# Edge targets narrowed to int16 once in the table stage of a graph layer, and loaded as int16 in the message stage

**Profiler page.** One profiled execution on the slowest core, in us unless ns is written; L12 is line 12 of the kernel. 1 busy time (PEld: TensorE's weight loads), 2 busy tenths in 40 slices (PEclk: granted clock), 3 DMA queues, 4 the chain that ended last, 5 costly groups with the idle time before them and its releaser, 6 DMA issues. The chain is left out here.

```text
span 3639.1 us, 63262 instructions
## 1 busy us (share of the span) xinstructions
PE 2508.6 (69%) x12504; PEld 1816.1 (50%) x12504; DVE 2373.6 (65%) x9742; ACT 1524.8 (42%) x4803; POOL 1694.2 (47%) x1700
## 2 busy tenths in 40 slices
PE   8546666666666665666666666666666589999998
PEld 6434444444444444444444444444444456666666
DVE  6356666766766766766766766666766655556665
ACT  5334444444444444444444444444544321222221
POOL 0366666666666666666666666666666100000000
PEclk9867776776777777776777677676767799999999
DMA  6644444444444444444444444444444211111110
GB/s 200 206 133 147 146 145 143 148 144 144 147 147 143 148 146 144 146 147 144 146 147 144 146 146 145 146 147 144 145 147 144 72 51 41 35 35 35 38 44 32
DMA packets 237334, 454.58 MB, mean 125 GB/s; under 512 B 58037, under 2 KB 167697, under 8 KB 237137
## 3 DMA queue, kind: packets, MB, share of 16 engines
q0 software_dynamic: 80544, 229.59, 23.5%
q1 hardware_dynamic: 155386, 222.20, 17.7%
q10 hardware_dynamic: 1207, 1.09, 0.1%
HBM read 409.72 MB, written 43.00 MB: 124 GB/s over the span
## 5 line engine op out<-in xcount | busy, mean ns | idle before, releaser
L623 POOL DMA_INDIRECT rows<-table,idx x1666 | 1680.3, 1009 | 1031.2 <-issue 477.1
L716 PE MATMUL bank<-msg,oh 128*128 128x260 f32 x3332 | 1167.2, 520 | 43.5 <-issue 30.3
L716 PEld LDWEIGHTS bank<-msg,oh 128*128 128x128 f32 x3332 | 855.7, 265 | 230.6 <-issue 34.3
L918 ACT ACTIVATE msg<-rows,we 128x65 f32<-128x65 f32 x1904 | 478.5, 333 | 0.4
L1175 DVE TENSOR_TENSOR msg<-rows,bank 128x520 f32<-128x520 f32 x595 | 377.2, 686 | 1.1 <-ACT carry L938 0.9
L723 PE MATMUL bank<-last_p,oh_b 128*128 128x15 bf16 x1666 | 63.2, 174 | 434.4 <-DVE last_p L1213 97.3
L809 PE MATMUL bank<-rows,msg 128*128 128x256 f32 x1536 | 340.6, 378 | 0.0
L796 PE MATMUL bank<-rows 128*128 128x512 f32 x768 | 335.5, 594 | 4.4 <-DMA rows<-in_L_ffn_W 4.4
L809 PEld LDWEIGHTS bank<-rows,msg 128*128 128x128 f32 x1536 | 288.4, 189 | 51.4 <-issue 10.6
L736 PE MATMUL bank<-ident,lastmax 70*128 70x70 f32 x240 | 74.6, 408 | 337.2 <-DVE lastmax L1253 327.4
L723 PEld LDWEIGHTS bank<-last_p,oh_b 128*128 128x128 bf16 x1666 | 52.6, 102 | 506.9 <-issue 182.0
(11 more groups left out here) (199 smaller groups left out, 3556.4 us busy)
## 6 DMA issues: line engine op xcount, KB each, us to landing
dst_b<-in_dst SPq DMA_DIRECT2D x122, 896.0 KB
rows<-table,idx POOLq DMA_INDIRECT x1666
tab_w<-table SPq DMA_DIRECT2D x121, 134.5 KB
x_w<-in_x_rows SPq DMA_DIRECT2D x121, 128.0 KB
x_mid<-x_o SPq DMA_DIRECT2D x119, 128.0 KB
table<-msg SPq DMA_DIRECT2D x50, 269.0 KB, 3.0
rows<-x_mid SPq DMA_DIRECT2D x26, 512.0 KB, 3.7
msg<-in_x_rows SPq DMA_DIRECT2D x51, 256.0 KB, 3.1
```

The costliest lines, as they stand in the source:

```text
L623: pool.indirect_dma_start(rows[:, slot, t, :], None, table, bass.IndirectOffsetOnAxis(ap=idx[slot][:, t:t + 1], axis=0), bounds_check=None ...
L716: mm = pe.matmul(psA, oh[:, of, t, :], msg[:, of, t, :], start=(t == 0), stop=(t == TILES - 1))
L918: ins = act.activation(head_cols(msg[:, s, t, :])[:, h, :], head_cols(rows[:, at.slot(), t, 0:HC1])[:, h, :], ACT.Copy, scale=we[:, t, h:h ...
```

**Old kernel.**

| | before |
|---|---|
| median of 3 runs | 3642.16 us (3640.92 to 3642.37) |
| the profiled execution | 3640.8 us, span 3639.1 us |
| PE busy | 2508.6 us (69%) |
| VectorE (DVE) busy | 2373.6 us (65%) |
| ScalarE (ACT) busy | 1524.8 us (42%) |
| GpSimd (POOL) busy | 1694.2 us (47%) |
| mean granted TensorE clock | 0.773 of full |
| DMA | 454.58 MB, mean 125 GB/s |
| stages | table to about 130 us, messages to about 2880 us, feed-forward to the end |

**Task.**

```python
# N = 12500 rows of 256, E = 212500 edges (src, dst int32, sorted by dst), H = 4 heads of C = 64
def gnn(x, src, dst, W, att_src, att_dst, bias, gamma, beta):
    h = (x @ W).reshape(n, H, C)
    a_src = jnp.einsum('nhc,hc->nh', h, att_src)
    a_dst = jnp.einsum('nhc,hc->nh', h, att_dst)
    alpha = jax.nn.leaky_relu(a_src[src] + a_dst[dst], 0.2)
    amax = jax.ops.segment_max(alpha, dst, num_segments=n)
    alpha = jnp.exp(alpha - amax[dst])
    asum = jax.ops.segment_sum(alpha, dst, num_segments=n)
    alpha = alpha / (asum[dst] + 1e-16)
    out = jax.ops.segment_sum(alpha[:, :, None] * h[src], dst, num_segments=n)
    return jax.nn.relu(layer_norm(out.reshape(n, H * C) + bias) * gamma + beta)

x = x + gnn(_layernorm(x), src, dst, ...)
x = x + ffn(_layernorm(x), ...)      # 256 -> 512 -> 256, gelu, two of eight experts
```

**Modification.** The targets are read once as int32 at the start of the table stage, limited to 32767 and narrowed to int16 by GpSimd (the padding value 1 << 20 becomes 32767, above every node number), and stored to a new tensor in HBM, `dst16`, after 36 of the 50 pairs. The two loads of every message step, `dst_s` and `dst_b`, read from it into tiles of int16. The comparisons are the same instructions on the narrower tiles. The buffers of the narrowing lie in the ring of gathered rows, which is unused until then.

```diff
@@ -21,6 +21,7 @@
 
 F32 = mybir.dt.float32
 BF16 = mybir.dt.bfloat16
+I16 = mybir.dt.int16
 I32 = mybir.dt.int32
 U32 = mybir.dt.uint32
 ALU = mybir.AluOpType
@@ -36,6 +37,7 @@
 RING = 4
 ROWS_RING = 4
 PAIR_RING = 4
+TOP16 = (1 << 15) - 1
 NEG_SLOPE, LN_EPS, DEN_EPS = 0.2, 1e-5, 1e-16
 ROOT_SEED = 1597463007.0
 BIG = 1e30
@@ -130,6 +132,7 @@
     SHIFT, HAS = HC1, HC1 + H
     AW = HAS + 1
     SCHED = 256
+    assert N + 2 * P <= TOP16
     assert STEPS + 8 <= SCHED and SR <= P and D == H * C
     QB = GROUP // P
     PAIRS = BLOCKS // 2
@@ -149,6 +152,7 @@
 
         bank = [ctx.enter_context(nc.psum_tensor(f"bank{i}", [P, 512], F32)) for i in range(8)]
         table = nc.dram_tensor("table", [BLOCKS * P, TW], F32, kind="Internal").ap()
+        dst16 = nc.dram_tensor("dst16", [chunks * CHUNK], I16, kind="Internal").ap()
         x_mid = nc.dram_tensor("x_mid", [XO_ROWS, D], F32, kind="Internal").ap()
 
 
@@ -184,8 +188,8 @@
 
         spare = sb("spare", [1, TILES], I32)
         idx = [sb(f"idx{i}", [P, TILES], I32) for i in range(RING)]
-        dst_s = sb("dst_s", [SR, 2, P], I32)
-        dst_b = sb("dst_b", [P, 2, CHUNK], I32)
+        dst_s = sb("dst_s", [SR, 2, P], I16)
+        dst_b = sb("dst_b", [P, 2, CHUNK], I16)
         tab_w = sb("tab_w", [P, RING, TW])
         x_w = sb("x_w", [P, RING, D])
         rows = sb("rows", [P, RING, TILES, TW])
@@ -273,6 +277,9 @@
         fxn = part(flat_msg, 2 * TILES * HC1 - 2 * QB * D, 2, QB, D)
         assert 2 * TILES * HC1 - 2 * QB * D >= max(TILES * HC1, 2 * KF * GROUP)
         slot_size, n_w = TILES * TW, 2 * KD * F
+        EP = chunks * TILES
+        wide = flat_rows[:, 0:EP].bitcast(I32)
+        narrow = flat_rows[:, EP:2 * EP].bitcast(I16)[:, 0:EP]
         fx = part(flat_rows, 0, 3, QB, D)
         w1_sb = part(flat_rows, slot_size, 2, KD, F)
         w2_sb = part(flat_rows, slot_size + n_w, 2, KF, D)
@@ -288,6 +295,9 @@
         s_tab = [sem(f"s_tab{i}") for i in range(PAIR_RING)]
         s_pad = sem("s_pad")
         s_sched = sem("s_sched")
+        s_wide = sem("s_wide")
+        s_narrow = sem("s_narrow")
+        s_dst16 = sem("s_dst16")
         s_first_idx = sem("s_first_idx")
         s_idx = [sem(f"s_idx{i}") for i in range(RING)]
         s_dst = [sem(f"s_dst{i}") for i in range(2)]
@@ -439,6 +449,7 @@
             sp.dma_start(rt[:, 0, :], row(br)).then_inc(s_fwr, 16)
             for i, v in enumerate((f_gamma, f_beta)):
                 sp.dma_start(f_aff[:, i, :], row(v).to_broadcast([P, D])).then_inc(s_fwr, 16)
+            sp.dma_start(wide, dst[0:P * EP].rearrange("(p e) -> p e", p=P)).then_inc(s_wide, 16)
 
             def pair(at, more):
                 if more:
@@ -466,9 +477,9 @@
                 sp.dma_start(idx[slot][:, :], src_t[bass.ds(c * P, P), :]).then_inc(s_idx[slot], 16)
 
             def load_dst(slot, c):
-                sp.dma_start(dst_s[:, slot, :], dst.rearrange("(t o e) -> t o e", o=1, e=P)
+                sp.dma_start(dst_s[:, slot, :], dst16.rearrange("(t o e) -> t o e", o=1, e=P)
                              [bass.ds(c * TILES, TILES), :, :].to_broadcast([TILES, R5, P])).then_inc(s_dst[slot], 16)
-                sp.dma_start(dst_b[:, slot, :], dst.rearrange("(a e) -> a e", e=CHUNK)
+                sp.dma_start(dst_b[:, slot, :], dst16.rearrange("(a e) -> a e", e=CHUNK)
                              [bass.ds(c, 1), :].to_broadcast([P, CHUNK])).then_inc(s_dst[slot], 16)
 
             def load_window(at, lead):
@@ -502,10 +513,16 @@
                         load_window(at, 3)
 
             sp2.credit(sp, rounds=2)
-            pairs(0, PAIRS // PAIR_RING * PAIR_RING)
+            pairs(0, SCHED_AT[1])
+            sp.wait_ge(s_narrow, 1)
+            hold(sp, s_sp_held)
+            sp.dma_start(dst16[0:P * EP].rearrange("(p e) -> p e", p=P), narrow).then_inc(s_dst16, 16)
+            pairs(SCHED_AT[1], PAIRS // PAIR_RING * PAIR_RING)
             for at in each_pair(PAIRS // PAIR_RING * PAIR_RING, PAIRS):
                 pair(at, False)
             total = steps_to_run(sp)
+            sp.wait_ge(s_dst16, 16)
+            hold(sp, s_sp_held)
             for j in range(2):
                 load_dst(j, sp.value_load(step_tab[0:1, 1, j:j + 1], min_val=0, max_val=chunks - 1))
             for j in range(PAIR_RING):
@@ -593,6 +610,8 @@
             pool.memset(carry[:, :], 0.0).then_inc(s_pool, 1)
             pool.memset(mask[:, :], 0.0).then_inc(s_pool, 1)
             pool.memset(x_o[:, :, :], 0.0).then_inc(s_pool, 1)
+            pool.wait_ge(s_wide, 16)
+            pool.tensor_scalar(narrow, wide, float(TOP16), None, ALU.min).then_inc(s_narrow, 1)
             total = steps_to_run(pool)
             for j in range(RING):
                 c = pool.value_load(step_tab[0:1, 1, j:j + 1], min_val=0, max_val=chunks - 1)
@@ -602,6 +621,7 @@
                 pool.sem_inc(s_idx[j], 16)
             for j in range(PAIR_RING):
                 pool.wait_ge(s_tab[j], 16 * (len(range(j, PAIRS, PAIR_RING)) + 1))
+            pool.wait_ge(s_dst16, 16)
 
             def gather(at, lo, hi):
```

**Estimate beforehand.** Two chains were taken to gate each message step's expand loads, ScalarE's copy with TensorE's turning just ahead of VectorE, so little of VectorE's saving would count. Sum: 3642 - 14 + 2 = 3630 us, range 3610 to 3645.

**Outcome.** Run time stayed within half a per cent, up by 0.12%.

| | before | after |
|---|---|---|
| median, runs of both kernels side by side | 3643.72 us (3639.54 to 3654.17) | 3648.55 us (3645.19 to 3652.62) |
| ratio after / before | | 1.0012, interval 1.0007 to 1.0017 |
| span of the profiled execution | 3639.1 us | 3647.0 us |

The kernel became 0.12% slower, 4.8 us, where 0.3% faster had been forecast. The interval leaves out 1, so the loss is real, if small.

What follows compares the result with a forecast made beforehand.

Steps and rivals of the forecast that it cites:

- the sum's gain of 14 us: Message stage: waits ahead of expand loads (13.7 us) and a fifth of turnings waiting for one-hots; 0.12 us a step saved.
- the order of the two chains: Message step: ScalarE's copy, then TensorE's turning, gates the expand loads; VectorE's one-hots and shift terms are 0.05 us behind.
- the size on VectorE: Message stage one-hots: a half falls from 677 to about 445 ns, saving 0.46 us a step, 55 us over 119 steps.
- the load of the targets on no path: Message stage: the load of the targets gets half as large, but nobody waits for it.
- the table stage 2 us: Start of the table stage: 0.85 MB of added reads costs at most 4 us, counted as 2 us.
- The narrowing itself hid: Table stage: the narrowing and its store were forecast to hide; no time was counted for them.
- The other side: Message and table stages: int16 no faster or frees nothing gating, added read costs 4 us; 3646 us; slower had chance 0.06.

**Why the prediction was wrong.**

**Why nothing was gained.** An ordinary message step ends when TensorE's count for the expand matmuls arrives, on which VectorE's next step and GpSimd's next gathers wait, and this count came at 22.3 us of the step in both kernels (22.27 and 22.28 in the median of the ordinary steps, those of 21 to 24.5 us). So the 55 us that the change takes from VectorE shortened nothing. In each step GpSimd issues fourteen gathers in two runs, with a pause behind each. The faster one-hots did act on the gathers: those beside them shortened, 0.53 us a step in all (16.06 to 15.53). But the pause behind the last gather, from its start to the next one's, grew by 0.56 us (3.31 to 3.87) and took this back. The gathers do bear on the step's length: with two of the fourteen left out the kernel was 358 us shorter, 3.0 us a step. Yet gathers that end 0.5 us earlier did not bring the count forward. The int16 loads and comparisons alone, without any work in the table stage, did the same (15.55 and 3.81), and that kernel took 1.0013 [1.0003, 1.0022] of the time before. That the saving is given back in this pause is shown; what holds TensorE's count is not. In an ordinary step before, the expand matmuls are recorded as over by 15 us and the sums behind them by 20.5, and yet both VectorE's next step and the next gather wait until 22.3. After, the sums break off in front of their last matmuls (the largest gap from start to start 1.46 us in the median, 0.57 before) and end at 22.7, and the count comes at 22.3 again. The ends of matmuls are modelled in the profile, their starts are not, and the expand matmuls start 8 us ahead of the count.

**The step that failed.** It was the sum's gain of 14 us, 0.12 us a step: the waits ahead of the expand loads (TensorE's spreading of the shift terms over the edges) that the trace put down to VectorE, 13.7 us, and a fifth of the steps in which the turning (TensorE's transposes of the one-hots) waits for the one-hots, were taken as time that would come off the end. Both were rightly read: the turning waited for the one-hots in 25 of 118 steps before and in 1 after, and the first wait went from 13.7 to 1.1 us. But an earlier start of the expand matmul does not make the step shorter. In the short steps, one behind each long one, VectorE was the gate; there the turning began 0.2 us earlier after the change (10.19 to 9.98 in the median) and the expand loads 0.36 us (11.44 to 11.08), and the steps stayed as long as they were (19.94 and 19.91 us). With a copy of over 0.2 us put behind each half of the one-hots of the kernel before, the expand loads began 0.9 us earlier in the step, VectorE being their gate, and the median step was 22.24 us against 22.26. That kernel ran at 0.9926 [0.9911, 0.9941], but not by a shorter median step. The prediction had looked between the end of one group of sums and the start of the next, and there it named the order of the two chains rightly for the ordinary steps; it had not asked whether that stretch sets the step. A sign of the answer stood in the trace before: the next step's first instruction comes after a wait of 2.05 us for TensorE, and GpSimd's wait of 2.19 us ends 0.8 us later. The releaser that the profile names is TensorE's last piece; the kernel waits there for the expand matmuls, the first of which had started 8.2 us earlier.

```profile
1519.62 0.51 DVE L1185 TENSOR_REDUCE edge_v<-bank 128x112 f32<-128x336 f32 x1 [2.05 <-PE bank L765]
```

**Right: the size on VectorE.** 445 ns a half were forecast from 677, 446 were measured, and 55 us over the 119 steps were saved (161.2 to 106.0). The prediction's own terms, 200 ns fixed and the rest halved, give 439 rather than 445; the difference is small. The Trainium skill, in "VectorE: DVE Perf Modes", section "The perf-mode tier table (the rule you actually need)", gives an operation of a tensor with a scalar twice the rate on 16-bit data in SBUF that it has on 32-bit data; its table is for bf16 and fp32, and the trace agrees for int16 and int32 input with bf16 output (446 and 677 ns) if some 200 ns are fixed; with one size measured, the fixed part is not shown.

**Right: the order of the two chains.** In the median of the steps of up to 24.5 us the turning started at 12.66 us of the step before and 12.67 after, behind ScalarE's copy of the one-hots, and the expand matmul at 14.12 and 14.13, while the shift terms came 0.44 us earlier.

**Not contradicted: the load of the targets on no path.** Half of its bytes gone, the DMA share of the message stage fell from 0.48 to 0.43, with no gain. With the int16 targets loaded twice the ratio was 1.0020 [1.0010, 1.0029] against 1.0012 [1.0007, 1.0017] with one load, so that by the intervals at most about 0.2% is left for the bytes.

**The loss.** The prediction gave the table stage 2 us. The narrowing itself hid: it took GpSimd 4.42 us, at 20.74 us of the span, long ahead of the gathers. In the profiled executions the first message step began at 207.5 us before and 208.7 after, 1.2 us later, but at 211.5 in a kernel with the table stage of before, so that this start varies by more than what is looked for. All 118 steps together took 2668.2 and 2673.9 us, one execution each. The narrowing and the store alone cost 1.0014 [1.0005, 1.0023], the int16 loads and comparisons alone 1.0013 [1.0003, 1.0022], both together 1.0012 [1.0007, 1.0017]. So the table stage is not shown to be the whole loss: the message part loses by itself. These do not add up, and their intervals allow almost any split; how the 4.8 us divide stays open.

**The other side.** The strongest way to end slower was given as int16 that runs no faster or frees nothing that gates, with the added read at its full 4 us, at 3646 us. The loss of 4.8 us is close to those 4 us, but by luck in part: int16 did run faster, what it freed gated nothing in the end, and no run shows that the read cost 4 us.

**What to carry to other kernels.**

Before counting what an earlier start inside a pipelined step is worth, find which wait ends the step, and ask what releases it; a wait that the saving removes is only worth its time if the step's last release moves too: here 12.6 us of such waits went, and the release stayed. Work taken from an engine beside GpSimd's gathers can shorten the gathers and still gain nothing, so follow the saving through to the next step's first instruction. A trial with one operation more, at the place where one is to be made shorter, shows early whether time there matters at all, but look at what else it moves: here it also changed how the one-hots fall on the gathers.

**What was not expected of the hardware.**

- **A gather can take longer beside VectorE's one-hots, and where they fall decides it.** In the steps shown, gathers take 0.94 to 0.95 us mostly, 1.17 and 1.35 us beside the two int32 halves, and 0.94 and 1.10 us beside the int16 halves. The first int32 half starts 0.37 us into its gather, and the gather ends 0.13 us behind it. With the copies on the kernel before, an int32 half starts 0.64 us into its gather; the gather took 0.94 us, and the half 0.75 instead of 0.67 us (the two rows below). The Trainium skill, in "SBUF — State Buffer", section "SBUF: two separate sides", says that GpSimd and a VectorE instruction in a mode with two ports exclude each other from a shared pair of ports, and that the descriptors of a DMA issued from GpSimd wait for it. The lengths above agree with that; no run here separates the ports from another cause.

```profile
1499.53 0.94 POOL L627 DMA_INDIRECT rows<-table,idx  x1 [2.55 <-remote]
...
1500.17 0.75 DVE L1179 TENSOR_SCALAR ohT<-dst_b,node 128x896 bf16<-128x896 int32 x1 [0.20 <-issue]
```

- **Two added copies a step made the kernel faster.** 160 fp32 elements copied behind each half of the one-hots gave 0.9926 [0.9911, 0.9941] on the kernel before and 0.9905 [0.9889, 0.9922] on the kernel after. Every sixth step is 26.3 to 27.7 us long otherwise; with the copies 20 steps over 24.5 us became 2, and 1. With twelve gathers one is left. The copies also shortened the gathers, to 953 and 951 ns in the mean from 1010 and 975, and no run tells which of the two made the gain. What makes the long steps long was not found; the queue of instruction loads has 188 packets with the copies as without them.
- **TensorE's counts arrive late.** In one step of the kernel after, the matmuls that the reduction `node_v` waits for are recorded as over at 1506.7 us, but it starts at 1511.12 (the row below). In nine of ten ordinary steps (21 to 24.5 us) it starts 1.43 to 1.55 us behind the end of a run of gathers before, and 1.42 to 1.71 us after. In the step of the kernel before that is shown above, the counts of the expand matmuls and of the three pieces behind them arrive within 0.28 us, from 1519.60 to 1519.88. At the end of the step the release came 1.32 us behind the last gather's end before, and 1.86 us after (medians), so a fixed distance from the gathers it is not. No run here separated the gathers from what else ends there.

```profile
1511.12 0.38 DVE L1264 TENSOR_REDUCE node_v<-bank 128x70 f32<-128x210 f32 x1 [3.13 <-remote]
```

- **TensorE's clock rose and gave nothing.** The mean granted clock of the message stage was 0.71 before and with the table stage's work alone, 0.76 after and with the int16 message part alone; between the levels of 1.2 and 2.4 GHz more of the stretch was at the higher. TensorE was busy 84 us less, and the step kept its length.
